# A gated attention and mixture-of-experts block on 8 cores: every expert in two runs over 256 tokens, a new order of the engines

## What was changed

The number of narrow chunks goes from 14 to 22, so no joint unit is left and there are 44 units where 36 were. The scores of a pair are made in two steps, each with its own half of the masks. Where a group's first gate_up waited for high and low parts of the rows, it now waits for the high part alone, runs the 2 of 3 products that need no more, and then waits for the low part. The last unit has its gate and up parts in two PSUM banks; VectorE multiplies the up part by the router's weight in one product of 256 columns, where it multiplied the gated part in two of 128, and the last down starts on the high parts. The lists of all five engines are new, with 78 matmuls on zeros where there were 79. The SILU branches, which were not used, are gone. Lists of GpSimd, ScalarE and VectorE are left out here.

```diff
-NARROW = SHARED_CHUNKS + 8
+NARROW = SHARED_CHUNKS + 16
 UNITS = [(0, s) for s in range(NARROW)] + [(1, s) for s in range(SHARED_CHUNKS)] + \
     [(None, s) for s in range(NARROW, CHUNKS)] + [(1, s) for s in range(SHARED_CHUNKS, NARROW)]
 TAIL = len(UNITS) - 1
...
     "PE":
-        "queries:0 mask:0 score:0 queries:1 mask:1 score:1 turn0:0 turn1:0 value0:0 value1:0 turn1:1 turn0:1 "
-        "value1:1 value0:1 project:0 project:1 route:0 queries:2 gate_up:0 route:1 gate_up:1 weigh:0 "
-        "gate_up:2 weigh:1 mask:2 score:2 down:0 gate_up:3 gate_up:4 down:1 turn0:2 turn1:2 value0:2 value1:2 "
-        "gate_up:5 gate_up:6 gate_up:7 down:2 project:2 down:3 queries:3 route:2 gate_up:8 down:4 gate_up:9 "
-        "weigh:2 down:5 mask:3 score:3 gate_up:10 down:6 down:7 gate_up:11 turn1:3 turn0:3 value1:3 value0:3 "
-        "gate_up:12 down:8 down:9 down:10 project:3 gate_up:13 route:3 down:11 gate_up:14 gate_up:15 down:12 "
-        "weigh:3 down:13 gate_up:16 down:14 gate_up:17 gate_up:18 down:15 gate_up:19 gate_up:20 down:16 "
-        "down:17 gate_up:21 down:18 down:19 gate_up:22 down:20 gate_up:23 down:21 gate_up:24 down:22 "
-        "gate_up:25 down:23 down:24 gate_up:26 gate_up:27 down:25 gate_up:28 gate_up:29 gate_up:30 gate_up:31 "
-        "down:26 down:27 gate_up:32 gate_up:33 down:28 gate_up:34 gate_up:35 down:29 down:30 down:31 down:32 "
-        "down:33 down:34 down:35",
+        "mask_rest:0 queries:0 mask:0 score0:0 score1:0 queries:1 mask:1 mask_rest:1 score1:1 score0:1 "
+        "turn0:0 turn1:0 value0:0 value1:0 turn0:1 turn1:1 value0:1 value1:1 project:0 route:0 queries:2 "
+        "project:1 route:1 gate_up:0 weigh:0 gate_up:1 mask:2 score0:2 weigh:1 gate_up:2 mask_rest:2 score1:2 "
+        "gate_up:3 down:0 down:1 gate_up:4 turn0:2 turn1:2 gate_up:5 value0:2 value1:2 down:2 gate_up:6 "
+        "queries:3 gate_up:7 mask_rest:3 down:3 project:2 down:4 score1:3 route:2 gate_up:8 down:5 gate_up:9 "
+        "down:6 gate_up:10 down:7 weigh:2 gate_up:11 down:8 mask:3 gate_up:12 score0:3 down:9 gate_up:13 "
+        "down:10 gate_up:14 gate_up:15 turn0:3 down:11 turn1:3 down:12 value0:3 gate_up:16 gate_up:17 down:13 "
+        "value1:3 down:14 down:15 gate_up:18 gate_up:19 down:16 gate_up:20 down:17 project:3 gate_up:21 "
+        "down:18 gate_up:22 route:3 down:19 gate_up:23 gate_up:24 down:20 gate_up:25 weigh:3 down:21 "
+        "gate_up:26 gate_up:27 down:22 down:23 down:24 down:25 down:26 down:27 gate_up:28 gate_up:29 "
+        "gate_up:30 gate_up:31 gate_up:32 gate_up:33 down:28 gate_up:34 gate_up:35 gate_up:36 down:29 down:30 "
+        "gate_up:37 down:31 gate_up:38 gate_up:39 down:32 down:33 down:34 down:35 gate_up:40 gate_up:41 "
+        "gate_up:42 down:36 down:37 gate_up:43 down:38 down:39 down:40 down:41 down:42 down:43",
     "SP":
-        "x:0 x:1 x:2 gates:0 x:3 keys:1 values:0 weights:0 values:1 weights:1 weights:2 route:0 weights:3 "
-        "keys:2 weights:4 weights:5 values:2 weights:6 weights:7 values:3 weights:8 weights:9 weights:10 "
-        "combine:0 keys:3 spread:0 weights:11 weights:12 weights:13 spread:1 weights:14 weights:15 weights:16 "
-        "weights:17 weights:18 combine:1 weights:19 weights:20 spread:2 weights:21 spread:3 spread:4 spread:5 "
-        "spread:6 spread:7 y:0 y:1",
+        "x:0 x:1 keys:1 gates:0 weights:0 values:0 x:2 values:1 weights:1 weights:2 route:0 weights:3 "
+        "weights:4 weights:5 values:2 x:3 weights:6 keys:2 weights:7 keys:3 weights:8 combine:0 weights:9 "
+        "weights:10 weights:11 spread:0 weights:12 weights:13 weights:14 values:3 spread:1 weights:15 "
+        "weights:16 weights:17 weights:18 spread:2 weights:19 weights:20 spread:3 weights:21 combine:1 "
+        "spread:4 y:0 spread:5 spread:6 spread:7 y:1",
...
-WARM = {("start", 0): 24, ("queries", 0): 3, ("score", 0): 7, ("turn0", 0): 4, ("turn1", 0): 1, ("value0", 0): 4, ("turn1", 1): 6, ("turn0", 1): 3, ("value0", 1): 8, ("project", 0): 14, ("project", 1): 5}
+WARM = {("start", 0): 22, ("queries", 0): 5, ("score1", 0): 3, ("turn0", 0): 8, ("value0", 0): 3, ("turn0", 1): 4, ("value0", 1): 6, ("value1", 1): 3, ("project", 0): 14, ("project", 1): 10}
...
-    return ((("ffn", 2), ("att", 0), ("att", 1), ("ffn", 0), ("ffn", 1))[(n - LAST_NARROW) % 5],)
+    ring = [(("ffn", 2), ("att", 0), ("att", 1), ("ffn", 0), ("ffn", 1))[(n + i - LAST_NARROW) % 5] for i in range(2)]
+    return tuple(ring if n == TAIL else ring[0:1])
...
-            return places if both(n) else [places[0][:, 0:GROUP], places[0][:, GROUP:]]
+            if len(places) == 2:
+                return [place[:, 0:tokens_of(n)] for place in places]
+            return [places[0][:, 0:GROUP], places[0][:, GROUP:]]
 
         def act(n):
             kind, i = act_place(n)
             return (act_both if kind == "both" else act_one)[:, i, :]
+
+        tail_up = act_one[:, (TAIL + 1) % ACTS, :]
...
+            def weigh_tail():
+
+                load, _ = spread_of(TAIL)
+                ve.wait_ge(spread_loaded[load % RING], 16 * (load // RING + 1))
+                ve.wait_ge(gate_up_ready, TAIL + 1)
+                ve.wait_ge(upped, TAIL - 1)
+                nc.vector.tensor_tensor(tail_up[:, :], gate_up_ps(TAIL)[1], spread_row(TAIL), ALU.mult)\
+                    .then_inc(tail_weighted, 1)
...
                 for p, where in parts(n):
+                    if n < TAIL and s >= SHARED_CHUNKS:
+                        ve.wait_ge(weighted, expert_count(n))
+                    else:
+                        ve.wait_ge(gated, n + 1)
                     if n >= TAIL:
-                        load, _ = spread_of(n)
-                        ve.wait_ge(spread_loaded[load % RING], 16 * (load // RING + 1))
-                        if n in SILU:
-                            ve.wait_ge(act_ready, n + 1)
-                        else:
-                            ve.wait_ge(gated, tanh_count(n))
-                        nc.vector.tensor_tensor(a[:, where], a[:, where], spread_row(n)[:, where], ALU.mult)\
-                            .then_inc(tail_weighted, 1)
-                for p, where in parts(n):
-                    if n >= TAIL:
-                        ve.wait_ge(tail_weighted, GROUP_PAIRS * (n - TAIL) + p + 1)
-                    elif s >= SHARED_CHUNKS:
-                        ve.wait_ge(weighted, expert_count(n))
-                    elif n in SILU:
-                        ve.wait_ge(act_ready, n + 1)
-                    else:
-                        ve.wait_ge(gated, tanh_count(n))
+                        ve.wait_ge(tail_weighted, 1)
+                        up = tail_up[:, :]
                     nc.vector.scalar_tensor_tensor(
-                        out=product_of(n)[:, where], in0=a[:, where], scalar=2.0 if n in SILU else 1.0,
-                        in1=up[:, where], op0=ALU.mult, op1=ALU.mult).then_inc(upped, 1)
...
+            def two(out_ap, a_hi, a_lo, b_hi, first):
+
+                nc.tensor.matmul(out_ap, a_hi, b_hi, start=first, stop=False, skip_group_check=True)
+                nc.tensor.matmul(out_ap, a_lo, b_hi, start=False, stop=False, skip_group_check=True)
...
             def mask(p):
+
                 before = bank_user_before(p)
                 if p == 0:
                     te.wait_ge(masks_made, 2)
                 if before is not None:
                     te.wait_ge(scaled[0], before + 1)
+                    te.wait_ge(combine_t_copied, before + 1)
+                cover(p, 1)
+
+            def mask_rest(p):
+
+                before = bank_user_before(p)
+                if p == 0:
+                    te.wait_ge(masks_made, 2)
+                if before is not None:
                     te.wait_ge(scaled[1], before + 1)
                     te.wait_ge(turned_copied[1], before + 1)
-                    te.wait_ge(combine_t_copied, GROUP_PAIRS if p == 2 else p)
-                for r in range(1, STRIPES):
-                    cover(p, r)
-
-            def score(p):
+                if p == 2:
+                    te.wait_ge(combine_t_copied, GROUP_PAIRS)
+                cover(p, 2)
+                cover(p, 3)
+
+            def score(p, half):
                 te.wait_ge(query_copied, p + 1)
                 te.wait_ge(keys_loaded[p % 2], 16 * STRIPES * (p // 2 + 1))
-                cover(p, 0)
-                for half in range(2):
-                    for k in range(KC):
-                        for b in range(2):
-                            for r in (2 * half, 2 * half + 1):
-                                rows, tokens = slice(32 * r, 32 * r + 32), slice(b * SEQ, (b + 1) * SEQ)
-                                last = nc.tensor.matmul(
-                                    banks(p)["stripes"][r][tokens, k * 2 * SEQ:(k + 1) * 2 * SEQ],
-                                    q_t[rows, p % 2, k, tokens], k_block[rows, p % 2, k, b, :],
-                                    start=False, stop=True, skip_group_check=True,
```

(69 more changed lines are left out.)

14 lines of the change are left out of this document (6 added, 8 removed), and 72 rows, old and new, of the table ORDER.

## The computation

```python
def _mha(q, k, v):                      # 16 heads of 16, causal, 64 tokens a batch
    scores = jnp.einsum('bhqd,bhkd->bhqk', qh, kh) / math.sqrt(hd)
    scores = jnp.where(causal[None, None], scores, MASKED_BIAS)
    attn = jax.nn.softmax(scores, axis=-1)
    out = jnp.einsum('bhqk,bhkd->bhqd', attn, vh)
...
x = x + jnp.tanh(g_xattn[0]) * _mha(_layernorm(x), ctx_2048, ctx_2048)
# second half, t = tokens, on x of the line above through _layernorm (here also x)
router_logits = x @ w_router
probs = jax.nn.softmax(router_logits, axis=-1)
topk_w, topk_ids = jax.lax.top_k(probs, TOP_K)          # 4 of 16 experts
topk_w = topk_w / jnp.sum(topk_w, axis=-1, keepdims=True)
combine = jnp.sum(jax.nn.one_hot(topk_ids, E) * topk_w[..., None], axis=1)
g = jnp.einsum('th,ehf->tef', x, w_gate)                # every expert, every token; F = 128
u = jnp.einsum('th,ehf->tef', x, w_up)
act = jax.nn.silu(g) * u * combine[:, :, None]
moe_out = jnp.einsum('tef,efh->th', act, w_down)
sg = jax.nn.silu(x @ w_sh_gate) * (x @ w_sh_up)         # 704 shared columns
shared = sg @ w_sh_down
out = moe_out + jax.nn.sigmoid(x @ w_sh_expert_gate) * shared
# result: the first x + jnp.tanh(g_ffn[0]) * out
```

## Baseline

| | |
|---|---|
| time, median of 3 | 134.25 us (134.22 to 135.45) |
| time of the profiled execution | 135.09 us |
| its span, slowest core (all: 131.6 to 133.3) | 133.3 us |
| TensorE matmul (PE) busy | 125.3 us (94%) x1103 |
| TensorE weight load (PEld) busy | 112.6 us (84%) |
| VectorE (DVE) busy | 95.5 us (72%) |
| ScalarE (ACT) busy | 64.0 us (48%) |
| GpSimd (POOL) busy | 57.0 us (43%) |
| chain that ended last, by engine | PE 74%; DVE 9%; DMA 5%; SPq 4%; ACT 3%; issue 2%; POOL 1% |
| HBM read | 15.32 MB |

### Profiler output for the unedited kernel

The page is one execution under the profiler, slowest core; times in us unless marked ns, Lnnn a source line. Parts: engine busy times, 40 slices in busy tenths (PEclk is TensorE's granted clock), DMA queues, the critical chain, the costliest instruction groups (busy, mean ns, idle before and its releaser), DMA issues.

```text
span 133.3 us, 3014 instructions; the slowest of 8 cores (131.6 to 133.3 us)
## 1 busy us (share of the span) xinstructions
PE 125.3 (94%) x1103; PEld 112.6 (84%) x1103; DVE 95.5 (72%) x258; ACT 64.0 (48%) x145; POOL 57.0 (43%) x78
## 2 busy tenths in 40 slices
PE   6999897988999989989999999999999999999991
PEld 4766676877989968989999988888889789999990
DVE  1668898999899998896897975765554445647672
ACT  0446955589775386654558631633213224315230
POOL 5307437861932926963700009418532133504400
PEclk9999999999999999999999988999999999999999
DMA  7699992699559888240004990050050040402002
GB/s 103 153 150 257 290 262 88 161 191 288 122 146 262 195 241 204 100 118 7 0 0 101 262 294 21 0 147 15 0 157 2 2 151 11 157 0 79 5 0 79
DMA packets 10307, 16.08 MB, mean 121 GB/s; under 512 B 1234, under 2 KB 6580, under 8 KB 10292
## 3 DMA queue, kind: packets, MB, share of 16 engines
q1 hardware_dynamic: 9716, 15.62, 43.0%
q10 hardware_dynamic: 576, 0.26, 1.7%
HBM read 15.32 MB, written 0.56 MB: 119 GB/s over the span
## 4 chain that ended last, share of the span: by engine, by line
PE 74%; DVE 9%; DMA 5%; SPq 4%; ACT 3%; issue 2%; POOL 1%; DVEq 0%; ACTq 0%
PE ffn_ps L933 14%; PE ffn_ps L934 13%; PE ffn_ps L935 13%; PE att_ps L933 8%; PE att_ps L935 8%; PE att_ps L934 8%; DMA raw<-in_weights 5%; PE att_ps L996 2%; SPq L406 2%; SPq L418 1%; DVE exponent L795 1%; ACT p_t L610 1%; PE ffn_ps L1081 1%; PE ffn_ps L996 1%; PE att_ps L1017 1%
## 5 line engine op out<-in xcount | busy, mean ns | idle before, releaser
L933 PE MATMUL ffn_ps<-x2t_hi,w_hi 128*128 128x256 f32 (+1 forms) x108 | 33.2, 307 | 0.6 <-DVE hidden L869 0.6
L935 PE MATMUL ffn_ps<-x2t_hi,w_lo 128*128 128x256 f32 (+1 forms) x108 | 32.3, 299 | 0.0
L934 PE MATMUL ffn_ps<-x2t_lo,w_hi 128*128 128x256 f32 (+1 forms) x108 | 32.3, 299 | 0.0
L544 POOL TENSOR_TENSOR probs<-probs,spread 128x512 f32<-128x512 f32 x8 | 10.3, 1292 | 29.9 <-DVE probs L833 29.9
L933 PEld LDWEIGHTS ffn_ps<-x2t_hi,w_hi 128*128 128x128 f32 x108 | 20.4, 189 | 1.9 <-issue 1.2
L935 PEld LDWEIGHTS ffn_ps<-x2t_hi,w_lo 128*128 128x128 f32 x108 | 20.4, 189 | 0.7
L934 PEld LDWEIGHTS ffn_ps<-x2t_lo,w_hi 128*128 128x128 f32 x108 | 20.5, 190 | 0.5
L551 POOL TENSOR_TENSOR w_lo<-raw,w_hi 128x256 fp32r<-128x256 f32 (+1 forms) x22 | 17.7, 818 | 3.4 <-ACT w_hi L644 3.4
L673 ACT ACTIVATE hidden<-ffn_ps 128x256 fp32r<-128x256 f32 (+2 forms) x28 | 11.4, 413 | 15.8 <-DVE ffn_ps L861 13.1
L544 POOL TENSOR_TENSOR act_one<-act_one,spread 128x256 f32<-128x256 f32 x15 | 12.1, 808 | 14.8 <-DVE act_one L833 14.8
L644 ACT ACTIVATE w_hi<-raw 128x768 fp32r<-128x768 f32 x21 | 17.4, 839 | 1.6 <-DMA raw<-in_weights 1.6
(11 more groups left out here) (131 smaller groups left out, 267.5 us busy)
## 6 DMA issues: line engine op xcount, KB each, us to landing
raw<-in_weights SPq DMA_DIRECT2D x21, 384.0 KB, 7.4
spread<-combine_rows SPq DMA_DIRECT2D x8, 512.0 KB, 6.9
v_raw<-in_values SPq DMA_DIRECT2D x4, 264.0 KB, 6.6
k_block<-in_keys SPq DMA_DIRECT2D x12, 64.0 KB, 4.1
resid<-in_x SPq DMA_DIRECT2D x4, 128.0 KB, 3.4
out<-resid SPq DMA_DIRECT2D x4, 128.0 KB, 1.8
k_block<-in_keys ACTq DMA_DIRECT2D x4, 64.0 KB, 4.0
raw<-in_last_gate_up SPq DMA_DIRECT2D x1, 128.0 KB, 5.9
```

The lines of the kernel that those rows point to most:

```text
L544: nc.gpsimd.tensor_tensor(act(n), act(n), spread_row(n), ALU.mult).then_inc(weighted, 1)
L933: nc.tensor.matmul(out_ap, a_hi, b_hi, start=first, stop=False, skip_group_check=True)
L934: nc.tensor.matmul(out_ap, a_hi, b_lo, start=False, stop=False, skip_group_check=True)
L935: return nc.tensor.matmul(out_ap, a_lo, b_hi, start=False, stop=last, skip_group_check=True)
```

## On the chip

Change in run time: +2.1%.

The changed kernel takes 137.70 us (136.31 to 138.01, 4 runs); the kernel before, run beside it, 134.85 us (134.22 to 139.18, 4 runs). The ratio is 1.021, interval 1.0122 to 1.0298: slower, though the interval leaves open whether by more or less than 2%. Ratios leave out runs in the chip's slower state, so they need not be the quotient of two medians. The profiled execution took 137.71 us, with a span of 135.9 us.

A forecast was written before the change was run, and what follows sets the result against it. The prediction took TensorE to bound the kernel once the experts run, with early gains to be won from 24 to 32 us. It summed 134.25 + 0.4 - 1.3 = 133.35 us and predicted 133.3 us, range 131.4 to 135.2.

The forecast's parts named there:

- 0.4 us more, on the path: Joint experts on TensorE: 96 wide matmuls, 22.6 us, become 192 narrow ones, 23.0 us, costing 0.4 us more.
- 1.3 us won: From 24 us to a little later: nearly all the 1.2 us of idle TensorE there filled, 1.3 us won.
- both score halves as newly put ahead of the first down: Early stage: new order puts a fourth gate_up (1.4 us) and both score halves ahead of the first down; within 1.3 us won.
- the first gate_up starts without the rows' low part: Early stage: the first gate_up need not wait for the rows' low part; no size of its own, within 1.3 us won.
- into the gaps of group 1's attention: Group 0 gets eight more units to put into gaps of group 1's attention; counted within the 1.3 us won.
- The opposite case: VectorE, nearly full until 32 us, held up: no early gain, 0.4 us pace, about 1 us waits, 135.7 us; slower 0.18.
- The last unit: End of the kernel: the last unit's shorter chain priced at nothing, as TensorE has other downs to run beside it.

## Review

### Why the prediction was wrong

The prediction was 133.3 us, range 131.4 to 135.2, with slower at 0.18. Measured: 137.70 us, ratio 1.021 (1.0122 to 1.0298).

**The main cause of the outcome.** The new order made two kinds of loss of about equal size. First, ScalarE's tanh of the gates was put second on its list, where it waits for a 1 KB load; on the core where that load was latest in the profiled run TensorE idled 1.2 us at 9 to 10 us, its granted clock was 0.50 from 13 to 15 us, and that core's span was 135.9 us among cores of 133.1 to 134.0. With the tanh alone put back the kernel took 136.32 us, no core fell in ten runs, and 1.4 us of the loss were gone. Second, the cores at full clock lose 2.0 us from the start of the network's second half to the last matmul (111.4 us against 109.4): 0.5 won early, 1.9 lost between 39 and 72 us, 0.6 lost to narrow matmuls. The 1.9 us hardly show as pauses: between the value matmuls of pair 2 and of pair 3 (the third and the last quarter of a core's tokens) TensorE changes 23 times between attention and feed-forward matmuls instead of 11, and its idle time there is 0.24 us where it was 0.34. A part of the 2.0 is balanced by a start that is some 0.4 us earlier once the gates are back (18.97 against 19.37).

**"0.4 us more, on the path" for the joint experts.** Right in kind, a little small: 192 x 0.1202 - 96 x 0.2345 = 0.57 us, and from 72 us to the end, where only the pace differs, the kernel loses 0.6.

**"1.3 us won" between 24 us and a little later.** This term failed in size. The idle time was filled as said (from the transposes of the second half to the end of pair 2's values it fell from 2.17 to 0.84 us), but only 0.47 us came out of it, for most of it was filled with things that cost: five more matmuls on zeros, 0.5 us, and pair 2's scores and masks cut in two, 0.7 us. The prediction also named both score halves as newly put ahead of the first down; pair 2's scores stood ahead of it in the old list too, and only the fourth gate_up is new there. One part of the reasoning named no gain at all: that the first gate_up starts without the rows' low part. It stands behind pair 1's router matmuls in the new list and so starts later, 5.47 us behind pair 0's transposes instead of 4.18; with it put ahead of them it started at 4.10 and the last matmul did not move (111.42 against 111.41).

**Eight more feed-forward units "into the gaps of group 1's attention".** This is the step that failed most. The prediction took the gaps as free room, part of the 1.3 us won; the stretch lost 1.9 us instead, so that up to 72 us 1.4 us were lost where 1.3 were to be won. Before the change TensorE had few gaps from 39 to 58 us: one pause of 0.34 us, on two cores of eight another of 0.6. To interleave, the new order cuts pair 3's attention into pieces, and pieces cost. Where a matmul of one kind follows one of the other, feed-forward starts come 0.2 us apart instead of 0.12; such late starts took 1.65 us more than before, 1.2 of it right at the changes. 32 score matmuls in a row take 0.65 us, 16 take 0.60, and the cut scores and masks took 0.54 and 0.20 us more. The rest of the attention got 0.5 us back. With the scores of all four pairs cut in the kernel before, and nothing else changed, it took 136.7 us where it had taken 135.03; of that, 1.1 us fell ahead of the second half of the network and 0.5 to 0.8 behind it. In the changed kernel the cost was not won back singly: with pair 3's scores joined, its masks and scores went from 1.94 to 1.26 us of TensorE, and TensorE waited for VectorE and ScalarE instead, up to 0.9 us for low parts on one core; the kernel took 137.1 us, where with only the gates moved it took 136.32.

**The opposite case, "VectorE ... held up by the new order ... about 1 us of new waits, 135.7 us".** It came within 0.6 us of the 136.3 us measured with the gates moved back, in part by luck: it was on the right engine and at the wrong place. Until 32 us VectorE made TensorE wait less than before (idle 0.5 us of 24 to 32 us instead of 1.2); from 40 on it was fuller, and this is the smaller part of the 1.9 us. With no joint experts all 22 weight chunks must be split into high and low parts before group 0 (pairs 0 and 1) is done. From 54 to 70 us VectorE spends 7.57 us on low parts of weights, before the change 3.02 (core 3 of each). And each takes longer, 0.88 us against 0.71 over 40 to 90 us, beside a GpSimd that is busy for 22.79 us of 40 to 72 us instead of 16.63. With GpSimd's low parts of six chunks left out, TensorE has no idle time in this stretch and it is 0.7 us shorter; that much of the 1.9 us is waiting for handed-over parts, and 1.2 us are left. With VectorE's left out it is 0.4 us shorter at most; with half of VectorE's handed to GpSimd it is 2.4 us longer, partly at half clock.

```profile
54.00:62.00 8.00, 3.12 (x3) 1.00 0.74 217
62.00:70.00 8.00, 4.45 (x5) 1.00 0.44 117
```

These are the windows of the changed kernel on core 3, for VectorE's low-part line alone: length, busy time and count, clock, DMA.

**The clock.** The prediction had no term for it, and it cost the 1.4 us. TensorE's clock stood at 1.00 in the early stages before, and the earlier place of a small load's reader on ScalarE's list, and 4 zero matmuls fewer behind it, were left at nothing without a reason. The high part of weight chunk 0 was moved up the same list: in a run with the gates moved back and VectorE's low parts left out, one core waited 1.43 us for that load, TensorE idled 1.29 us, and that core took 135.6 us among cores of 132.7 to 133.7.

**The last unit.** Priced at nothing, rightly as far as the traces show: from the end of pair 3's values on, TensorE ran without a pause in both kernels up to its last matmul, and the 0.6 us lost there are pace.

Shown by runs: the wait for the gates, the place of the first gate_up, the price of cut scores in the kernel before, and that 0.7 us of the stretch from 39 to 72 us go with the low parts made by GpSimd. Measured in the traces, but with no run that takes it away: the 1.65 us of late feed-forward starts, the size of the loss through narrow matmuls, and that the missing joint experts bring the chunks' deadlines forward. No run has the 44 narrow units in the old order, so what the units cost and what the order costs are not parted by experiment. Open: why a pause of over 1 us is followed by a fallen clock on one core and not on another, and why some cores have a further pause of 0.6 us ahead of pair 1's router matmuls (the first gate_up at 6.10 instead of 5.47 us), which the profile puts down to no releaser.

### What to carry to other kernels

Read what an early instruction waits for before moving it up an engine's list: a 1 KB load that nobody needs yet can hold back the copy that TensorE waits for, and the slowest of 8 cores pays. A pause of TensorE of a little over 1 us in its early stage can cost 2 us more through the clock, as on one core here, so price such a pause by what may follow it, not by its length. Before interleaving two kinds of matmul, count the changes between them and read their price from start times: the busy share does not show it (31.8 of 32 us here, with 1.9 us lost). A piece put between may also fill a wait, as pair 3's did, so joining the pieces again wins little by itself; joining them and relieving VectorE together was not tried.

### What the runs showed of the hardware

- The clock falls late and for a while: after a pause of 1.2 us at 9.2 to 10.4 us it was at 1.00 until 12 and 0.50 from 13 to 15 us. After a pause of 1.3 us at 26.6 to 27.9 us it fell in the slice from 29 to 30 us and was still at 0.50 from 34 to 35 us. Cores of the same runs with pauses of 0.9 to 1.0 us kept theirs. Length alone does not decide it: pauses of 1.29 us at 11.6 us (one core of the run with the scores of pairs 1 and 3 joined) and 1.32 us at 23.2 us (changed kernel, core 4) were not followed by a fall, and of seven cores that paused 1.6 us at 48 us in one run four fell.
- Beside a GpSimd product, small SBUF instructions of VectorE (a product of 16 columns, a copy of 4, another product of 16) lasted until its end, to within 0.05 us in three cases; two MATCH instructions beside the same product did not.
- Score matmuls on 32-row tiles cost nearly nothing more for 32 than for 16 (0.65 against 0.60 us), as long as nothing stands between them.
- One mask matmul among feed-forward matmuls took 0.4 us of TensorE, four masks in a row 0.54.
